# Second projection: fewer transposing copies on POOL in the first and middle rounds, and the next stage's first chunk loaded in the last round

## Chip, cores, metric

One core of a Trainium2 chip runs one program. The metric is device time in microseconds for one execution, as the median of three runs. The kernel has one launch, and all its work is on the five engines and the DMA engines of that core: PE (TensorE), DVE (VectorE), ACT (ScalarE), POOL (GpSimd) and SP (SyncE, which issues every DMA here).

## What is computed

`x` has 384 x 384 positions with 128 channels. Two layers follow each other, each on a group-normalised input with a residual. The change is in the second one.

```python
def _L1_conv_ref(pair, Wa, ba, Wb, bb):
    left = jnp.einsum('bikd,ed->bike', pair, Wa) + ba
    right = jnp.einsum('bkjd,ed->bkje', pair, Wb) + bb
    upd = jnp.einsum('bikd,bkjd->bijd', left, right)
    return pair + upd

x = x + _L0_conv_ref(_gn(x), ...)     # first layer
x = x + _L1_conv_ref(_gn(x), Wa, ba, Wb, bb)
```

Channels lie on the partitions in the projections. Every value that goes into a matmul is carried as two f16 halves, a rounded one and the residue that rounding left, so each product takes three matmuls.

## The kernel before

The stages run one after the other: statistics, first projection, first mixing (`mix` with `mix0_`), the join, then the second projection (`project1`) and the second mixing (`mix` with `mix1_`). The change touches the last two.

**`project1`** reads the joined activations `x1` from HBM, normalises them, splits them into halves, multiplies by Wa ("left") and Wb ("right") and stores both results as `a_parts` and `b_parts` in HBM. It walks nine squares of 128 x 128 positions, in ten **rounds**: round 0 does the left side of square 0, rounds 1 to 8 do the left side of square q and the right side of square q-1, and round 9, the last, does the right side of square 8. A square has 16 **units** of 8 rows (a unit is 128 x 1024 elements). A **step** `s` is 16 positions of one side, four batches `m`, each with its own PSUM bank. A step of the left side takes two units, so round 0 has 8 steps with two units each, rounds 1 to 8 have 16 steps with one new unit each, and round 9 has 8 steps with none.

What each engine does for a unit, in the lines of the profile:

- SP loads it into `x` (L1301, three buffers). The load of unit v+3 waits until the residue of unit v is made.
- ACT rounds it into `yh` (L1386, `split`, four buffers). The split of unit v waits on `turned` for unit v-4.
- DVE makes the residue `yl` (L1410).
- POOL makes a transposed copy of both for the right side, `yth<-yh` (L1366) and then `ytl<-yl` (L1369), and counts `turned` after the second.
- PE multiplies (L1352 to L1355). The left side reads `yh` and `yl`, and the right side of the following round reads `yth` and `ytl`; it waits until all 16 units of its square are turned.

For each batch ACT evacuates the rounded half from PSUM (L1396), DVE the residue (L1419), into one of three `stage` tiles. After two steps SP stores the tile (L1308, 2048 KB).

**`mix1`** multiplies, channel by channel, parts of `a_parts` with parts of `b_parts`, in 16 chunks of 8 channels. A chunk is eight loads (L771, 1152 KB each: four of `pb`, four of `pa`) into one of two buffers. Beside them run four-deep residual loads (L776, L788) and stores of the result (L786). PE's first matmul (L814) waits for all eight loads of chunk 0.

Each engine runs its own instruction list in order, and SP's DMAs all go to one hardware queue. At the end of `project1` SP waits until all stores have landed (L1329); only then does `mix1` issue its first load.

Of the kernel before, what the change touches and what calls it, by code (L numbers as in the profile page):

```python
# [704 lines left out]
def mix(nc, p, name, out, residual):  # L705
# [8 lines left out]
    with ExitStack() as ctx:  # L714
        sb = lambda n, s, d: ctx.enter_context(nc.sbuf_tensor(name + n, s, d))
        pa = [sb(f"pa{k}", [128, KT, N, 2, CH], F16) for k in range(2)]
        pb = [sb(f"pb{k}", [128, KT, NB, 2, CH, IB], F16) for k in range(2)]
        OR = 4
# [4 lines left out]
                for k in range(2)]  # L723
        loaded = [p.sem(f"{name}_parts_loaded{k}") for k in range(2)]
        mixed = p.sem(f"{name}_mixed")
# [32 lines left out]
        with nc.Block() as block:  # L758
            @block.sync
            def _(sp):  # L760
                def load(chunk, k, piece):
# [9 lines left out]
                    sp.dma_start(dst, src[chunk, :, :, at, :].rearrange("t p b n -> p t (b n)")).then_inc(loaded[k], 16)  # L771
                for piece in range(8):
                    load(0, 0, piece)
                if not sums:
# [450 lines left out]
def project1(nc, p):  # L1225
# [8 lines left out]
    with ExitStack() as ctx:  # L1234
# [4 lines left out]
        x = [sb(f"x{k}", [C, UR, 128], F32) for k in range(XR)]  # L1239
        yh = [sb(f"yh{k}", [C, UR, 128], F16) for k in range(YR)]  # L1240
        yl = [sb(f"yl{k}", [C, UR, 128], F16) for k in range(YR)]
        yth = [sb(f"yth{k}", [C, 128, 128], F16) for k in range(2)]
        ytl = [sb(f"ytl{k}", [C, 128, 128], F16) for k in range(2)]

# [5 lines left out]
        turning = p.sem("sq_turning")  # L1250
        turned = p.sem("sq_turned")
        projected = p.sem("sq_projected")
        v_hi = p.sem("sq_value_hi")
# [31 lines left out]
        def bank_of(n, right):  # L1285
            order = "p i (h c) -> p h c i" if right else "p i (h c) -> p i h c"
            return bank[n % 8][:, :, :].rearrange(order, c=CH)

        def split_in(s, left, right):

            if not left:
                return ()
            return (YR + s,) if right else (YR + 2 * s, YR + 2 * s + 1)

        with nc.Block() as block:
            @block.sync
            def _(sp):
# [7 lines left out]
                def store(q, k, g, right):  # L1305
# [3 lines left out]
                                 stage[k][:, :, :, :].rearrange("p h b n -> p h (b n)")).then_inc(stored[k], 16)  # L1309

                def load_ahead(v):

                    if v + XR < SQUARES * U:
                        sp.wait_ge(x_lo, v + 1)
                        load((v + XR) // U, (v + XR) % U)
# [4 lines left out]
                for q in range(SQUARES + 1):  # L1320
                    left, right = q < SQUARES, q > 0
                    for s, (g, r) in enumerate(steps(left, right)):
                        for v in split_in(s, left, right):
                            load_ahead(q * U + v)
                        if g % 2:
                            sp.wait_ge(v_lo, first_batch(q) + (s + 1) * B + LO0)
                            store(q - int(r), tile_of(q, s // 2)[0], g - 1, r)
                for k in range(SR):
                    sp.wait_ge(stored[k], 16 * (SQUARES * G // SR))  # L1329

            @block.tensor
            def _(pe):
                def body(q, k, left, right):
                    for s, (g, r) in enumerate(steps(left, right)):
                        wh, wl = (p.lbh, p.lbl) if r else (p.lah, p.lal)
                        if r and g == 0:
                            pe.wait_ge(turned, q * U)
                        for m in range(B):
# [21 lines left out]
            def _(pool):  # L1360
                def turn(q, k, u):

                    at = slice(u * UR, (u + 1) * UR)
                    pool.wait_ge(x_hi, q * U + (u + 1))
                    pool.sem_inc(turning, 1)
                    pool.tensor_copy(yth[k][:, :, at], yh[u % YR][:, :, :].rearrange("p r j -> p j r"))  # L1366
                    pool.wait_ge(x_lo, q * U + (u + 1))
                    pool.sem_inc(turning, 1)
                    pool.tensor_copy(ytl[k][:, :, at], yl[u % YR][:, :, :].rearrange("p r j -> p j r")).then_inc(turned, 1)  # L1369

# [9 lines left out]
            def _(act):  # L1380
                def split(q, u):
                    v = q * U + u
                    act.wait_ge(loaded[v % XR], (v // XR + 1) * 16)
                    if v >= YR:
                        act.wait_ge(turned, q * U + u - (YR - 1))
                    act.activation(yh[u % YR][:, :, :], x[v % XR][:, :, :], ACT.Copy, scale=p.st1[:, 0:1]).then_inc(x_hi, 1)  # L1386

                def body(q, k, left, right):
                    for s, (g, r) in enumerate(steps(left, right)):
                        tile, before = tile_of(q, s // 2)  # L1390
                        for m in range(B):
# [3 lines left out]
                            act.wait_ge(projected, first_batch(q) + (n + 1))  # L1395
                            act.activation(half_of(tile, g, r, 0, m), bank_of(n, r), ACT.Copy).then_inc(v_hi, 1)  # L1396
                            for j, u in enumerate(split_in(s, left, right)):
                                if m == 2 * j + 1 and q * U + u < SQUARES * U:
                                    split(q + u // U, u % U)
# [5 lines left out]
            def _(dve):  # L1405
# [7 lines left out]
                def body(q, k, left, right):  # L1413
                    for s, (g, r) in enumerate(steps(left, right)):
                        tile = tile_of(q, s // 2)[0]
                        for m in range(B):
                            n = s * B + m
                            dve.wait_ge(v_hi, first_batch(q) + (n + 1))
                            dve.tensor_tensor(half_of(tile, g, r, 1, m), bank_of(n, r), half_of(tile, g, r, 0, m),  # L1419
                                              ALU.subtract).then_inc(v_lo, 1)  # L1420
                            for j, u in enumerate(split_in(s, left, right)):
                                if m == 2 * j + 1 and q * U + u < SQUARES * U:
# [24 lines left out]
def build(nc, x, ln_vectors, W_proj, W_gate, W_ab, WaT, WbT, bias_ab, identity, centering, group_mean,  # L1447
# [9 lines left out]
    with ExitStack() as ctx:  # L1457
# [19 lines left out]
        with ExitStack() as early:  # L1477
# [29 lines left out]
            mix(nc, p, "mix0_", p.ab, None)  # L1507
            join0(nc, p, io)
        project1(nc, p)
        mix(nc, p, "mix1_", out, p.x1)  # L1510

# [33 lines left out]
```

## Time and profile before

| | us |
|---|---|
| median of 3 runs (lowest, highest) | 4302.11 (4301.3, 4303.75) |
| the profiled execution | 4307.13 |
| span in its trace, first to last instruction | 4305.4 |
| mean granted TensorE clock | 0.952 |

The profiled execution is one run of its own, so terms worked out from its rows are taken from its span, and the result is then set beside the median. In the trace `project1` lies between about 2795 and 3538 us, `mix1` from there to the end. An engine's "idle before" is the time it waited ahead of an instruction, and what ended that wait is named behind the arrow.

### The profile page before, as it was taken

To read this page: it belongs to the slowest core of one execution; us is meant where nothing else is said; L and a number is where in the kernel's file an instruction comes from. 1 tells how busy PE (TensorE), PEld (TensorE's weight loads), DVE (VectorE), ACT (ScalarE), POOL (GpSimd) and SP (SyncE) were. 2 spreads that over 40 slices of the span, in tenths; PEclk is the share of its full clock that TensorE was granted. 3 is DMA by queue.
4 is the path that set the end of the run, shared out by engine and by line. 5 is a ranking of instruction groups with operands and counts; after the bars stand their busy time and mean duration, and the time that the engine had idled before them with its cause. 6 is when DMAs were issued, how large, how long until landed. Compare 5 with 4: busy or idle time off the path is not lost. (4 is left out here: it accounts for less than half of the span.)

```text
span 4305.4 us, 83894 instructions
## 1 busy us (share of the span) xinstructions
PE 3601.4 (84%) x29669; PEld 2922.1 (68%) x29669; DVE 2875.2 (67%) x5124; ACT 2474.9 (57%) x3849; POOL 2395.8 (56%) x1223
## 2 busy tenths in 40 slices
PE   6995999999998799997688888767777767887887
PEld 3554888888887688886344444457777765676666
DVE  7985777777776466667788888768888862222222
ACT  5874777777776455554566666546666642222222
POOL 1114666666665455554688888799999940000000
PEclk9997999999999899998899999989999988998899
DMA  7774898989887999995888888579999989999998
GB/s 245 266 256 161 289 315 285 317 292 309 299 290 218 365 373 384 382 380 216 312 324 323 324 324 321 220 224 328 325 329 327 327 296 402 406 406 407 405 404 333
DMA packets 959421, 1367.90 MB, mean 318 GB/s; under 512 B 25082, under 2 KB 817076, under 8 KB 953140
## 3 DMA queue, kind: packets, MB, share of 16 engines
q1 hardware_dynamic: 959284, 1366.01, 89.9%
q8 instruction: 93, 1.52, 0.1%
q14 instruction: 44, 0.36, 0.0%
HBM read 834.48 MB, written 531.44 MB: 317 GB/s over the span
## 5 line engine op out<-in xcount | busy, mean ns | idle before, releaser
L814 PE MATMUL mix_bank<-mix_pb,mix_pa 128*128 128x384 f16 x2304 | 771.0, 335 | 236.3 <-DMA mix_pa<-a_parts 236.3
L815 PE MATMUL mix_bank<-mix_pb,mix_pa 128*128 128x384 f16 x2304 | 769.0, 334 | 0.0
L816 PE MATMUL mix_bank<-mix_pb,mix_pa 128*128 128x384 f16 x2304 | 768.7, 334 | 0.0
L643 PE MATMUL zset<-const_rows,pj_rt 128*128 128x256 f16 x2304 | 628.7, 273 | 45.1 <-DMA pj_rt<-norm_rows 45.1
L1352 PE MATMUL sqbank<-kap,half_ones 128*128 128x128 f16 x2304 | 512.7, 223 | 180.1 <-DVE sq_stage L1419 137.7
L645 PE MATMUL zset<-wh,pj_yh 128*128 128x256 f16 x2304 | 628.8, 273 | 0.0
L646 PE MATMUL zset<-wl,pj_yh 128*128 128x256 f16 x2304 | 628.7, 273 | 0.0
L647 PE MATMUL zset<-wh,pj_yl 128*128 128x256 f16 x2304 | 628.6, 273 | 0.0
L910 DVE SCALAR_TENSOR_TENSOR mix_o<-mix_bank,mix_res 128x384 f32<-128x384 f32 x384 | 206.5, 555 | 565.1 <-PE mix_bank L816 401.3
L697 DVE SCALAR_TENSOR_TENSOR zset<-zset,pj_sig 128x512 f32<-128x512 f32 x576 | 401.9, 699 | 267.6 <-ACT pj_sig L669 267.6
L814 PEld LDWEIGHTS mix_bank<-mix_pb,mix_pa 128*128 128x128 f16 x2304 | 332.5, 144 | 300.9 <-issue 241.8
L622 POOL TENSOR_TENSOR pj_yl<-x_rows,pj_yh 128x512 f16<-128x512 f32 x288 | 333.6, 1158 | 315.5 <-ACT pj_yh L657 315.5
L895 ACT ACTIVATE mix_res<-mix_res,mix_st 128x1152 f32<-128x1152 f32 x128 | 173.0, 1352 | 577.2 <-DMA mix_res<-x 577.2
L844 POOL TENSOR_TENSOR mix_S<-mix_S,mix_sq 128x1152 f32<-128x1152 f32 x128 | 340.4, 2660 | 286.2 <-ACT mix_sq L831 286.2
L669 ACT ACTIVATE pj_sig<-zset 128x512 f32<-128x512 f32 x576 | 342.8, 597 | 219.1 <-PE zset L647 180.7
L1369 POOL COPY sq_ytl<-sq_yl 128x1024 f16<-128x1024 f16 x144 | 424.7, 2949 | 0.0
L615 POOL TENSOR_TENSOR x_rows<-x_rows,r_rows 128x512 f32<-128x512 f32 x288 | 365.4, 1269 | 57.7 <-POOLq L232 57.7
L1131 POOL TENSOR_TENSOR join_x<-join_gate,join_x 128x1536 f32<-128x1536 f32 x96 | 331.7, 3455 | 85.7 <-DVE join_gate L1173 85.7
L816 PEld LDWEIGHTS mix_bank<-mix_pb,mix_pa 128*128 128x128 f16 x2304 | 332.9, 144 | 57.0 <-issue 11.3
L815 PEld LDWEIGHTS mix_bank<-mix_pb,mix_pa 128*128 128x128 f16 x2304 | 332.6, 144 | 55.4 <-issue 12.8
L858 DVE TENSOR_TENSOR mix_o<-mix_bank,mix_o 128x384 f16<-128x384 f32 x384 | 214.2, 558 | 232.2 <-ACT mix_sq L831 232.2
L1352 PEld LDWEIGHTS sqbank<-kap,half_ones 128*128 128x128 f16 x2304 | 229.0, 99 | 204.0 <-DVE sq_yl L1410 124.4
(228 smaller groups left out, 10071.9 us busy)
## 6 DMA issues: line engine op xcount, KB each, us to landing
mix_pb<-b_parts SPq DMA_DIRECT2D x128, 1152.0 KB, 10.3
mix_pa<-a_parts SPq DMA_DIRECT2D x128, 1152.0 KB, 12.9
x_rows<-in_x SPq DMA_DIRECT2D x24, 3072.0 KB, 14.9
r_rows<-r_full SPq DMA_DIRECT2D x24, 3072.0 KB, 18.8
a_parts<-pj_stage_a SPq DMA_DIRECT2D x72, 1024.0 KB, 5.2
b_parts<-pj_stage_b SPq DMA_DIRECT2D x72, 1024.0 KB, 9.0
ab_sum<-mix_o SPq DMA_DIRECT2D x128, 576.0 KB, 7.8
join_x<-in_x SPq DMA_DIRECT2D x96, 768.0 KB
```

The lines of the kernel that those rows point to most:

```text
L615: pool.tensor_tensor(at, at, r[k][:, t:t + QT, kt * 128:(kt + 1) * 128], ALU.mult).then_inc(normed, 1)
L643: pe.matmul(dst, lhsT=rt[k][:, t0 // QT, kt * 128:(kt + 1) * 128], rhs=p.const_rows[:, u, w], start=True, stop=False)
L645: pe.matmul(dst, lhsT=hi, rhs=p.wh[:, w], start=False, stop=False)
L646: pe.matmul(dst, lhsT=hi, rhs=p.wl[:, w], start=False, stop=False)
L647: last = pe.matmul(dst, lhsT=lo, rhs=p.wh[:, w], start=False, stop=True)
L669: act.activation(sig[:, n % 4, :, :], zset[n % 4][:, :, 0:C], ACT.Sigmoid, scale=1.0 / WS).then_inc(sig_done, 1)
L697: dve.scalar_tensor_tensor(out=value, in0=value, scalar=1.0 / WS, in1=sig[:, n % 4, :, :], op0=ALU.mult, op1=ALU.mult).then_inc(prod_done, 1)
L814: pe.matmul(dst, lhsT=a_hi, rhs=b_hi, start=(kt == 0), stop=False)
L815: pe.matmul(dst, lhsT=a_hi, rhs=b_lo, start=False, stop=False)
L816: last = pe.matmul(dst, lhsT=a_lo, rhs=b_hi, start=False, stop=(kt == KT - 1))
L1352: pe.matmul(dst, lhsT=p.half_ones[:, :], rhs=p.kap1[:, int(r), :], start=True, stop=False)
L1369: pool.tensor_copy(ytl[k][:, :, at], yl[u % YR][:, :, :].rearrange("p r j -> p j r")).then_inc(turned, 1)
```

## The change

Three parts, all in `project1` and in how `mix1` begins.

1. **Round 0.** POOL makes only the `yth` copies. The residue copies `ytl` of even units are made by ACT (after the evacuation of batch 0), those of odd units by DVE (after batch 2).
2. **Rounds 1 to 8.** POOL makes all `yth` copies and the `ytl` copies of three units in four; that of every fourth unit (3, 7, 11, 15) is made by ACT, after batch 3 of every fourth step.
3. **Round 9 and the start of `mix1`.** One tensor `parts0` holds the chunk-0 buffers `pa0` and `pb0` of `mix1`, and lies in memory during `project1`; `yh` and the odd `yth` and `ytl` buffers are put into the same space, since they are done with by then. After the second step of round 9 SP issues seven of the loads of chunk 0 (8.9 MB); the last one, 0.5 MB of `b_parts` that round 9 itself writes, follows when all stores have landed. `mix1` then skips its own loads of chunk 0.

Who waits for turned units (PE, ACT, SP) now waits for POOL's count and for the counts of the two others.

```diff
@@ mix
-        pa = [sb(f"pa{k}", [128, KT, N, 2, CH], F16) for k in range(2)]
+        early = residual is not None
+        pa = [p.pa0 if early and k == 0 else sb(f"pa{k}", [128, KT, N, 2, CH], F16) for k in range(2)]
...
-                for piece in range(8):
-                    load(0, 0, piece)
+                if not early:
+                    for piece in range(8):
+                        load(0, 0, piece)
@@ project1
-        yh = [sb(f"yh{k}", [C, UR, 128], F16) for k in range(YR)]
+        yh = [left_over(2 * HALF + k * UR * 128, UR * 128) for k in range(YR)]
...
+        def low_by(v):
+            if v < U:
+                return "act" if v % 2 == 0 else "dve"
+            return "act" if v % 4 == 3 else "pool"
+
+        def wait_turned(engine, v):
+            engine.wait_ge(turned, v)
+            for sem, who in ((low_by_act, "act"), (low_by_dve, "dve")):
+                done = sum(low_by(w) == who for w in range(v))
+                if done:
+                    engine.wait_ge(sem, done)
+
+        def turn_low(engine, copy, sem, v):
+            u = v % U
+            engine.wait_ge(x_lo, v + 1)
+            copy(ytl[(v // U) % 2][:, :, u * UR:(u + 1) * UR],
+                 yl[u % YR][:, :, :].rearrange("p r j -> p j r")).then_inc(sem, 1)
...
+                        if q == SQUARES and s == 1:
+                            sp.wait_ge(projected, first_batch(q))
+                            wait_turned(sp, SQUARES * U)
+                            for pair in range(first_batch(q) // (2 * B) - SR, first_batch(q) // (2 * B)):
+                                sp.wait_ge(stored[pair % SR], 16 * (pair // SR + 1))
+                            load_next_stage(False)
                 for k in range(SR):
                     sp.wait_ge(stored[k], 16 * (SQUARES * G // SR))
+                load_next_stage(True)
...
+                    if not alone:
+                        pool.wait_ge(x_lo, q * U + (u + 1))
+                        pool.sem_inc(turning, 1)
+                        copy = pool.tensor_copy(ytl[k][:, :, at], yl[u % YR][:, :, :].rearrange("p r j -> p j r"))
+                    copy.then_inc(turned, 1)
...
                             act.activation(half_of(tile, g, r, 0, m), bank_of(n, r), ACT.Copy).then_inc(v_hi, 1)
+                            if not right and m == 0:
+                                turn_low(act, lambda to, of: act.activation(to, of, ACT.Copy), low_by_act, 2 * s)
+                            if left and right and m == 3 and s % 4 == 0:
+                                turn_low(act, lambda to, of: act.activation(to, of, ACT.Copy), low_by_act, q * U + s + 3)
...
+                            if not right and m == 2:
+                                turn_low(dve, dve.tensor_copy, low_by_dve, 2 * s + 1)
```

On POOL, at the start of round 2, the units 0 to 3 of a square stood like this before (`yth0` and `ytl0` are the transposed buffers of even rounds, `yh0` to `yh3` and `yl0` to `yl3` the four split buffers):

```order
L1366 COPY sq_yth0<-sq_yh0 128x128x8
L1369 COPY sq_ytl0<-sq_yl0 128x128x8
L1366 COPY sq_yth0<-sq_yh1 128x128x8
L1369 COPY sq_ytl0<-sq_yl1 128x128x8
L1366 COPY sq_yth0<-sq_yh2 128x128x8
L1369 COPY sq_ytl0<-sq_yl2 128x128x8
L1366 COPY sq_yth0<-sq_yh3 128x128x8
L1369 COPY sq_ytl0<-sq_yl3 128x128x8
```

At the same place POOL's list is now this (`parts0` is where `yh` lies now; `x2` means two such rows in a row, the second of them that of unit 4):

```order
L1421 COPY sq_yth0<-parts0 128x128x8
L1425 COPY sq_ytl0<-sq_yl0 128x128x8
L1421 COPY sq_yth0<-parts0 128x128x8
L1425 COPY sq_ytl0<-sq_yl1 128x128x8
L1421 COPY sq_yth0<-parts0 128x128x8
L1425 COPY sq_ytl0<-sq_yl2 128x128x8
L1421 COPY sq_yth0<-parts0 128x128x8 x2
```

The copy of `yl3` is gone from POOL; seven copies stand where eight stood.

In step 1 of round 0 (banks 4 to 7) ACT's list is now the following, with the splits written as `parts0<-sq_x`:

```order
L1453 ACTIVATE sq_stage0<-sqbank4 128x4x16x8
L1455 ACTIVATE sq_ytl0<-sq_yl2 128x128x8
L1453 ACTIVATE sq_stage0<-sqbank5 128x4x16x8
L1443 ACTIVATE parts0<-sq_x0,st1 128x1024
L1453 ACTIVATE sq_stage0<-sqbank6 128x4x16x8
```

The L1455 row is new, ahead of the second evacuation. DVE's list for the same step is this:

```order
L1481 TENSOR_TENSOR sq_stage0<-sqbank4,sq_stage0 128x4x16x8
L1481 TENSOR_TENSOR sq_stage0<-sqbank5,sq_stage0 128x4x16x8
L1472 SCALAR_TENSOR_TENSOR sq_yl2<-sq_x0,st1,parts0 128x1024
L1481 TENSOR_TENSOR sq_stage0<-sqbank6,sq_stage0 128x4x16x8
L1316 COPY sq_ytl0<-sq_yl3 128x128x8
L1481 TENSOR_TENSOR sq_stage0<-sqbank7,sq_stage0 128x4x16x8
```

The L1316 row is new, between the evacuations of batch 2 and batch 3.

On SP, from the first store of round 9 to the first residual load of `mix1`, the list is now this:

```order
L1338 DMA b_parts<-sq_stage2 128x16x512
L1355 DMA parts0<-b_parts 128x6144 x2
L1355 DMA parts0<-b_parts 128x4096
L1355 DMA parts0<-a_parts 128x3x1536 x4
L1338 DMA b_parts<-sq_stage0 128x16x512
L1338 DMA b_parts<-sq_stage1 128x16x512
L1338 DMA b_parts<-sq_stage2 128x16x512
L1355 DMA parts0<-b_parts 128x2048
...
L779 DMA mix1_res0<-x1 128x3x384
```

Before, the four stores of round 9 followed each other, and eight loads of chunk 0 stood behind the last of them, ahead of the residual loads. Now seven loads stand behind the first store of round 9 and one behind the last.

## Rows read from the trace of the kernel before

**Rows 1.** The page of the whole execution, busy time of each engine.
```profile
PE 3601.4 (84%) x29669; PEld 2922.1 (68%) x29669; DVE 2875.2 (67%) x5124; ACT 2474.9 (57%) x3849; POOL 2395.8 (56%) x1223
```

**Rows 2.** Stages in time: busy us of each engine, clock, DMA share, GB/s.
```profile
2800.00:2885.00 85.00, 52.35 (x637) 48.89 (x638) 56.88 (x54) 38.72 (x54) 84.45 (x34) 0.76 0.67 200
...
3035.00:3110.00 75.00, 58.49 (x1006) 56.11 (x1004) 63.57 (x78) 48.29 (x78) 75.00 (x33) 1.00 1.04 326
...
3530.00:3564.00 34.00, 0.00 (x0) 0.00 (x0) 0.23 (x1) 0.23 (x1) 0.00 (x0) 0.55 0.93 347
...
3611.00:3658.00 47.00, 38.04 (x218) 31.43 (x217) 12.92 (x24) 11.04 (x9) 0.00 (x0) 0.90 1.05 404
```

**Rows 3.** Waits, 2886 to 3486 us: us in total, times, longest us.
```profile
ACT sq_yh L1386 <- POOL sq_ytl L1369: 217.9, 124, 2.7
```

**Rows 4.** Timeline of POOL, one middle unit and the last copy of the stage.
```profile
3035.30 2.00 POOL L1366 COPY sq_yth<-sq_yh 128x1024 f16<-128x1024 f16 x1
3037.24 2.96 POOL L1369 COPY sq_ytl<-sq_yl 128x1024 f16<-128x1024 f16 x1
3040.15 1.98 POOL L1366 COPY sq_yth<-sq_yh 128x1024 f16<-128x1024 f16 x1
...
3495.62 1.89 POOL L1369 COPY sq_ytl<-sq_yl 128x1024 f16<-128x1024 f16 x1
```

**Rows 5.** ScalarE line 1386, 2886 to 3486 us: duration ns min/median/max.
```profile
L1386 ACT ACTIVATE sq_yh<-sq_x,st x124: 1148/1149/1152, 2885.3 to 3481.2; 128x1024 f16<-128x1024 f32 x124
```

**Rows 6.** Timeline of DVE, one middle unit.
```profile
3036.64 1.74 DVE L1410 SCALAR_TENSOR_TENSOR sq_yl<-sq_x,st,sq_yh 128x1024 f16<-128x1024 f32 x1 [0.73 <-ACT sq_yh L1386]
3038.30 2.47 DVE L1419 TENSOR_TENSOR sq_stage<-sqbank,sq_stage 128x512 f16<-128x512 f32 x4
```

**Rows 7.** Instructions that write the residue sq_yl: duration ns min/median/max.
```profile
L1410 DVE SCALAR_TENSOR_TENSOR sq_yl<-sq_x,st,sq_yh x144: 1285/1734/2990, 2800.4 to 3482.4; 128x1024 f16<-128x1024 f32 x144
```

**Rows 8.** DMA, 2886 to 3486 us: issues (KB each, median us to landing).
```profile
q1 hardware_dynamic: 254436, 193.79, 102.5%
...
a_parts<-sq_stage SPq DMA_DIRECT2D x31, 2048.0 KB, 9.5
...
sq_x<-x SPq DMA_DIRECT2D x121, 512.0 KB, 6.6
```

**Rows 9.** DMA, 2848.5 to 2851.5 us, a store alone.
```profile
DMA packets 1189, 1.16 MB, mean 385 GB/s; under 512 B 14, under 2 KB 1189, under 8 KB 1189
```

**Rows 10.** DMA, 2797 to 2802 us, loads alone.
```profile
DMA packets 2898, 1.46 MB, mean 292 GB/s; under 512 B 44, under 2 KB 2898, under 8 KB 2898
```

**Rows 11.** DMA, 3512 to 3530 us: rate in 40 slices, last-round stores alone.
```profile
GB/s 355 341 353 339 353 348 348 348 184 41 11 319 330 323 339 355 346 355 348 353 346 353 348 344 164 59 39 332 328 325 350 350 350 348 350 353 350 353 353 346
```

**Rows 12.** Timeline of ACT: four evacuations of a middle unit; two round-0 splits.
```profile
3036.51 2.04 ACT L1396 ACTIVATE sq_stage<-sqbank 128x512 f16<-128x512 f32 x4
...
2808.48 1.15 ACT L1386 ACTIVATE sq_yh<-sq_x,st 128x1024 f16<-128x1024 f32 x1 [0.71 <-DMA sq_x<-x]
...
2875.67 1.15 ACT L1386 ACTIVATE sq_yh<-sq_x,st 128x1024 f16<-128x1024 f32 x1 [2.67 <-POOL sq_ytl L1369]
```

**Rows 13.** DVE groups by line: busy us, mean ns of one.
```profile
L882 DVE CAST mix_halves<-mix_S 128x1152 f16<-128x1152 f32 x2 | 1.5, 760 | 0.1
```

**Rows 14.** Timelines of DVE, SP and PE at the change of stages.
```profile
3529.54 0.69 DVE L1419 TENSOR_TENSOR sq_stage<-sqbank,sq_stage 128x512 f16<-128x512 f32 x1 [0.20 <-ACT sq_stage L1396]
...
3495.40 35.23 SPq L1308 DMA_DIRECT2D b_parts<-sq_stage  x5
3538.22 2.21 SPq L771 DMA_DIRECT2D mix_pb<-b_parts  x4
3540.48 9.51 SPq L771 DMA_DIRECT2D mix_pa<-a_parts  x4
...
3564.47 0.54 PE L814 MATMUL mix_bank<-mix_pb,mix_pa 128*128 128x384 f16 x1 [35.60 <-DMA mix_pa<-a_parts]
```

**Rows 15.** All loads of L1301 (512 KB each).
```profile
DMA to landing us min/median/max: 3.8/5.9/9.9
```

More of the change, by code:

```diff
@@ L715, in mix @@
         sb = lambda n, s, d: ctx.enter_context(nc.sbuf_tensor(name + n, s, d))
-        pa = [sb(f"pa{k}", [128, KT, N, 2, CH], F16) for k in range(2)]
-        pb = [sb(f"pb{k}", [128, KT, NB, 2, CH, IB], F16) for k in range(2)]
+        early = residual is not None
+        pa = [p.pa0 if early and k == 0 else sb(f"pa{k}", [128, KT, N, 2, CH], F16) for k in range(2)]
+        pb = [p.pb0 if early and k == 0 else sb(f"pb{k}", [128, KT, NB, 2, CH, IB], F16) for k in range(2)]
         OR = 4
@@ L723, in mix @@
                 for k in range(2)]
-        loaded = [p.sem(f"{name}_parts_loaded{k}") for k in range(2)]
+        loaded = p.mix1_loaded if early else [p.sem(f"{name}_parts_loaded{k}") for k in range(2)]
         mixed = p.sem(f"{name}_mixed")
@@ L1239, in project1 @@
         x = [sb(f"x{k}", [C, UR, 128], F32) for k in range(XR)]
-        yh = [sb(f"yh{k}", [C, UR, 128], F16) for k in range(YR)]
+        HALF = 128 * 128
+        left_over = lambda at, n: p.parts0[:, at:at + n].rearrange("p (r j) -> p r j", j=128)
+        yh = [left_over(2 * HALF + k * UR * 128, UR * 128) for k in range(YR)]
         yl = [sb(f"yl{k}", [C, UR, 128], F16) for k in range(YR)]
-        yth = [sb(f"yth{k}", [C, 128, 128], F16) for k in range(2)]
-        ytl = [sb(f"ytl{k}", [C, 128, 128], F16) for k in range(2)]
+        yth = [sb("yth0", [C, 128, 128], F16), left_over(0, HALF)]
+        ytl = [sb("ytl0", [C, 128, 128], F16), left_over(HALF, HALF)]
         stage = [sb(f"stage{k}", [128, NCH, 2, 2 * CH * IB], F16) for k in range(SR)]
@@ L1251, in project1 @@
         turned = p.sem("sq_turned")
+        low_by_act = p.sem("sq_low_turned_by_act")
+        low_by_dve = p.sem("sq_low_turned_by_dve")
         projected = p.sem("sq_projected")
@@ L1309, in store, with load_next_stage @@
                                  stage[k][:, :, :, :].rearrange("p h b n -> p h (b n)")).then_inc(stored[k], 16)
+                def load_next_stage(rest):
+                    last = 2 * G
+                    b_of = lambda kt, at: (p.pb0[:, kt, at, :, :, :].rearrange("p b q c i -> p (b q c i)"),
+                                           p.b_parts[0, kt, :, at, :].rearrange("p b n -> p (b n)"))
+                    if rest:
+                        jobs = [b_of(KT - 1, slice(last, p.NB))]
+                    else:
+                        jobs = [b_of(kt, slice(0, p.NB)) for kt in range(KT - 1)] + [b_of(KT - 1, slice(0, last))]
+                        for z in range(4):
+                            at = slice(z * (p.NB // 4), (z + 1) * (p.NB // 4))
+                            jobs.append((p.pa0[:, :, at.start * IB:at.stop * IB, :, :].rearrange("p t i q c -> p t (i q c)"),
+                                         p.a_parts[0, :, :, at, :].rearrange("t p b n -> p t (b n)")))
+                    for dst, src in jobs:
+                        sp.dma_start(dst, src).then_inc(p.mix1_loaded[0], 16)
                 def load_ahead(v):
@@ L1336, in body @@
                         if r and g == 0:
-                            pe.wait_ge(turned, q * U)
+                            wait_turned(pe, q * U)
                         for m in range(B):
@@ L1363, in turn @@
                     at = slice(u * UR, (u + 1) * UR)
+                    alone = low_by(q * U + u) != "pool"
                     pool.wait_ge(x_hi, q * U + (u + 1))
                     pool.sem_inc(turning, 1)
[L1366 to L1369, printed above, removed]
+                    copy = pool.tensor_copy(yth[k][:, :, at], yh[u % YR][:, :, :].rearrange("p r j -> p j r"))
+                    if not alone:
[3 more added lines that the diff above has]
+                    copy.then_inc(turned, 1)
                 def body(q, k, left, right):
@@ L1384, in split @@
                     if v >= YR:
-                        act.wait_ge(turned, q * U + u - (YR - 1))
+                        wait_turned(act, v - (YR - 1))
                     act.activation(yh[u % YR][:, :, :], x[v % XR][:, :, :], ACT.Copy, scale=p.st1[:, 0:1]).then_inc(x_hi, 1)
@@ L1508, in build @@
             join0(nc, p, io)
+        p.parts0 = sb("parts0", [128, 2 * KT * N * 2 * CH], F16)
+        half = KT * N * 2 * CH
+        p.pa0 = p.parts0[:, 0:half].rearrange("p (t i q c) -> p t i q c", t=KT, i=N, q=2)
+        p.pb0 = p.parts0[:, half:2 * half].rearrange("p (t b q c i) -> p t b q c i", t=KT, b=p.NB, q=2, c=CH)
+        p.mix1_loaded = [p.sem(f"mix1_parts_loaded{k}") for k in range(2)]
         project1(nc, p)
```

## Prediction

> **What bounds the kernel now.** I read the page first: PE is busy 84% of the span and no engine is full [rows 1], so a share over the whole says nothing of this stage. The table of stages does: in a middle round POOL is busy 75.00 of 75 us, DVE 63.57, PE 58.49 at a granted clock of 1.00 (its 2.4 GHz level), ACT 48.29, and the DMA engines show a share of 1.04 at 326 GB/s [rows 2]. In `mix1` the share is 1.05 at 404 GB/s with PE at 38 of 47 us [rows 2]: there the DMA engines set the pace. In the waits of the middle rounds ACT stands 124 times, 217.9 us in all, for POOL's `ytl` copy [rows 3], which is once per unit, 1.76 us each; no wait for a load is among the long ones. So POOL sets the pace of `project1`: a unit takes it 4.85 us, from 3035.30 to 3040.15 [rows 4], and 124 splits from 2885.3 to 3481.2 give 595.9 / 123 = 4.845 us per unit [rows 5].
>
> **Middle rounds: POOL's part.** A `ytl` copy took 2.96 us in the middle and 1.89 us at the end, after the last `yl` had begun at 3482.4 [rows 4, 7]. DVE's `yl` starts at 3036.64 inside POOL's first copy and lasts 1.74 instead of the 1.28 of its fastest case [rows 6, 7]: the two engines hold each other up, and 2.96 - 1.89 = 1.07 us of the `ytl` copy is DVE's turn. Taking a `ytl` copy away gives back 1.89, not 2.96, because `yl` is still made and lies on the next copy. Four units cost POOL 4 x 4.845 - 1.89 = 17.49, or 4.37 per unit.
>
> **Who is next.** DVE needs 2.47 + 1.74 = 4.21 per unit [rows 6]. ACT needs 2.04 + 1.15 [rows 12, 5] and a quarter of one transposing copy. The trace has no such copy on ACT; its bounds are 1.15, as for 1024 elements in L1386 [rows 5], and 1.89, as for the same pattern on POOL [rows 4]. I take 1.15, since it is the same engine. That makes 3.48 to 3.66 per unit, and the new instruction and the added semaphore waits cost nothing as long as ACT's 1.76 us of waiting per unit covers them; without that cover the copy would cost 1.15 / 4 = 0.29 per unit. PE needs 58.49 / 75 x 4.845 = 3.78. All are below 4.37.
>
> The DMA engines are not. A unit loads 512 KB (0.524 MB) and stores half of 2048 KB (1.049 MB) [rows 8]. A store alone ran at 385 GB/s in round 0 and at about 350 in round 9 [rows 9, 11], loads alone at 292 [rows 10]. One after the other that is 1.049 / 0.385 = 2.72 or 1.049 / 0.350 = 3.00, mean 2.86, and 0.524 / 0.292 = 1.80: 4.66 us per unit. The bounds: 102.5% of the engines now [rows 8] against 1.05 where they are full [rows 2] leaves 4.845 x 1.025 / 1.05 = 4.73; everything at 385 would need 1.573 / 0.385 = 4.09, so that POOL's 4.37 decides. I take 4.66, from the rows with the same packets. The middle gives 123 x (4.845 - 4.66) = **23 us**, between 14 (4.73) and 58 (4.37).
>
> **Round 0.** Splits run from 2808.48 to 2875.67 over seven steps [rows 12], 9.60 us a step, bound by POOL in the same way. POOL keeps two `yth` copies a step, 3.8 us. What takes its place is a chain between ACT and DVE, in the new order: after a split DVE makes `yl` (1.28) and evacuates batch 2 (2.47 / 4 = 0.62), then makes its `ytl` copy; ACT's second split waits for that copy (1.15); then come an evacuation (2.04 / 4 = 0.51), ACT's copy (1.15), an evacuation (0.51) and the next split (1.15). DVE's copy is not in the trace; its bounds are 0 and 1.28 (`yl`), and the nearest row is a one-input cast from SBUF to SBUF, 0.76 for 1152 elements [rows 13], so 0.68 for 1024. Without a collision the chain is 1.28 + 0.62 + 0.68 + 4.47 = 7.05. But POOL's `yth` copy starts when `yl` ends and lasts 1.89; if DVE's copy has to wait for it as `yl` does, 1.89 - 0.62 = 1.27 is added: 8.32. I take the collision, since the rows show one between these engines. Gain 7 x (9.60 - 8.32) = **9 us**; 18 without collision, none with a copy of 1.28 on DVE and 1.89 on ACT (9.66).
>
> The Trainium skill (SBUF — State Buffer, "Who interferes with whom") says that DVE and GpSimd share one pair of ports as an exclusive lock, that a DVE copy in a two-port mode takes it as well, and that whoever starts second is blocked for the whole instruction. The 1.07 us above agree with it for `yl`; no row shows it for a DVE copy. By this rule the term is 9, without it 18.
>
> **Round 9 and the start of `mix1`.** Now: the last evacuation ends at 3530.23, SP issues the first load of chunk 0 at 3538.22, PE starts at 3564.47 [rows 14]; in between the queue moves 347 GB/s [rows 2]. After the change the order on the queue is one store of round 9, 8.92 MB of chunk 0, three stores, then the last 0.52 MB. The seven loads wait for the stores of round 8, the last of which is issued at 3495.40 [rows 14] and lands 9.5 us later [rows 8], 3504.9; I say 3506. From there 8.39 MB of stores at 350 take 24.0 and 8.92 MB at 404 take 22.1: 3552. The last store was known to have landed 7.99 us after its data was ready, of which 2.10 / 0.350 = 6.0 is transfer, so 2.0 for receipt: 3554. The remaining load is as large as a load of `x`, 3.8 at best [rows 15], so PE starts at about 3558 instead of 3564.47: **6 us**. The bounds: 1 (two us later, 6.6 to land [rows 8]) and 12 (all at 404, two us earlier). What follows in `mix1` is bound by bytes, so its end moves as its start does. SP took 2.21 + 9.51 = 11.7 us to issue eight such loads [rows 14], and behind them and behind the new wait stand the other three stores of round 9, the second of which may go out late. That stalls no evacuation: three tiles serve four stores, and the one used twice is stored ahead of the seven loads. POOL's backlog at the end of round 8 gets shorter too; the queue hides that, as it waits for round 8's stores.
>
> **Sum.** 23 + 9 + 6 = 38. The span 4305.4 becomes 4267, the profiled 4307.13 becomes 4269. The median lies 5.0 below that profiled run, so I predict a median of **4264 us**.
>
> **Rivals.**
>
> A (forecast, 50%): DMA engines bound the middle rounds. With its own bounds 4250 to 4283.
>
> B (25%): loads and stores overlap better than one after the other and POOL stays the bound at 4.37: 57 + 9 + 6 = 72, 4230; with the best ends of the other terms 87, 4215. For it: no wait for a load now, and a load lands 6.6 us after issue with a median far below the three units it has. Against it: 292 against 385 GB/s.
>
> The Trainium skill (DMA: Bandwidth & Descriptors, "Specifications") puts line rate at transfers of 512 B and up, which the rows of `x` (128 f32) just reach. By this rule loads would run like stores and B would hold; the 292 GB/s of [rows 10] speak against it.
>
> C (19%): the queue is full already at 102.5%, and the middle gives only 0 to 8 us: 4279 to 4302, middle 4287.
>
> D (6%), slower: DVE becomes the bound. If each `yl` meets a POOL copy at its worst, 2.99 us [rows 7], DVE needs 2.47 + 2.99 = 5.46 per unit: 123 x 0.615 = 76 lost, 15 won elsewhere, 4363. It decides once `yl` takes over 4.845 - 2.47 + 15 / 123 = 2.50 on the mean; now it is 1.74, and with fewer POOL copies it should meet them less.
>
> **How the numbers follow.** 0.2% or 8.6 us is about what a measurement of this kernel can tell from no change. A, B and three quarters of C are faster by more than that (89%), the rest of C is the same and D slower: 89, 5 and 6%. The range leaves out D, the best ends of B and the upper end of C: 4222 to 4288.
>
> **What would show it.** Right: middle units at about 4.66 us, POOL with gaps of some 0.3 us per unit, ACT waiting for loads or stored tiles instead of POOL, DMA share 1.05 or more at about 338 GB/s; round 0 with about 8.3 us a step and DVE's L1316 copies begun late behind POOL; PE's first matmul of `mix1` about 28 us after the last evacuation, where it is 34.2 now. Wrong: POOL at 75 of 75 us with units of 4.4 (B), units of 4.8 with loads landing after 10 us or more (C), `yl` at 2.5 us or more (D), or a last store of round 9 that lands so late that PE starts no earlier.

## The result and the profile after

The changed kernel takes 4282.79 us (median of 7 runs, 4272.7 to 4288.0), the kernel before 4300.78 (7 runs): ratio 0.9955 [0.9946, 0.9965], 18 us faster. That is inside the range and faster, as forecast, but 19 us short of the forecast.

The profiled execution of after took 4286.78 us with a span of 4285.0. The stages ahead of `project1`, whose code is the same in all kernels here, differ from one execution to the next: ACT's first split began between 2784 and 2799 us in the profiles of this study. So profiles are compared from the first split to PE's first matmul of `mix1`: 765.25 us before, 745.14 after. Of these 20.1 us, 1.6 came by the 21st split, 13.7 in the 123 units up to the last split, 4.8 behind it.

The table of stages, two stretches of middle rounds [rows 2], columns as there (PE, PEld, DVE, ACT, POOL, clock, DMA share, GB/s):
```profile
3050.00:3200.00 150.00, 121.29 (x2081) 117.68 (x2080) 146.81 (x162) 112.66 (x168) 120.56 (x53) 0.99 1.06 332
3200.00:3350.00 150.00, 118.92 (x2047) 114.33 (x2045) 150.00 (x161) 113.78 (x170) 135.03 (x57) 1.00 1.08 339
```
POOL is no longer full, as forecast; but DVE now is, which was at 63.57 of 75. The DMA engines stand at 1.08, where `mix1` has 1.05, so two resources look full, and this table alone does not say which one bounds. DVE's 150 also holds time in which a `yl` only waits, as the rows below show.

The waits from 2886 to 3460 us (us in total, times, longest) [rows 3]:
```profile
PE sqbank L1406 <- DVE sq_stage L1481: 119.0, 96, 8.6
ACT parts L1443 <- DMA sq_x<-x: 112.3, 53, 4.7
...
POOL sq_yth L1421 <- PE sqbank L1409: 37.2, 4, 11.1
POOL parts L1421 <- PE sqbank L1409: 23.2, 3, 8.2
```
ACT's 124 waits for POOL are gone. In their place stand waits for loads, and a new one: POOL, now ahead of the others by the end of a round, waits 60.4 us in 7 times for PE to finish the old transposed tiles.

The line of `yl` in the middle rounds (duration ns min/median/max) [rows 7]; its mean is 2.39 us, where it was 1.74:
```profile
L1472 DVE SCALAR_TENSOR_TENSOR sq_yl<-sq_x,st,parts x124: 1267/2536/10092, 2882.1 to 3464.9; 128x1024 f16<-128x1024 f32 x124
```
Why it grew is seen where DVE's and POOL's timelines are laid side by side [rows 4, 6]. DVE:
```profile
3210.34 2.52 DVE L1472 SCALAR_TENSOR_TENSOR sq_yl<-sq_x,st,parts 128x1024 f16<-128x1024 f32 x1
3212.78 2.47 DVE L1481 TENSOR_TENSOR sq_stage<-sqbank,sq_stage 128x512 f16<-128x512 f32 x4
3215.18 2.53 DVE L1472 SCALAR_TENSOR_TENSOR sq_yl<-sq_x,st,parts 128x1024 f16<-128x1024 f32 x1
3217.63 2.47 DVE L1481 TENSOR_TENSOR sq_stage<-sqbank,sq_stage 128x512 f16<-128x512 f32 x4
```
POOL, the same time:
```profile
3209.79 1.99 POOL L1421 COPY parts<-parts 128x1024 f16<-128x1024 f16 x1
3211.70 3.00 POOL L1425 COPY parts<-sq_yl 128x1024 f16<-128x1024 f16 x1
3214.63 4.94 POOL L1421 COPY parts<-parts 128x1024 f16<-128x1024 f16 x2
3219.52 1.96 POOL L1425 COPY parts<-sq_yl 128x1024 f16<-128x1024 f16 x1
```
A `yl` that comes while POOL copies ends 1.08 us after that copy (3212.86 against 3211.78): it has waited, and POOL's next copy is 1.0 longer, as it waits in turn. Then DVE evacuates for 2.47 us, in which POOL ends one copy of 1.89 and is inside the next, and so on. From `yl` to `yl` it is 4.84 us, and 1.07 + 2 x 1.89 = 4.85, although ACT has made a `ytl` here (POOL makes two `yth` in a row from 3214.63). I call it the lockstep: while POOL is behind with its copies, each unit contains two POOL copies, whoever makes the others. The evacuations, which read PSUM, keep 2.47 throughout. The Trainium skill (SBUF — State Buffer, "Who interferes with whom") tells of such an exclusive lock, where the second one is blocked for the whole instruction; these rows agree with it.

One `yl` was shut out altogether. DVE and then POOL:
```profile
3033.72 10.09 DVE L1472 SCALAR_TENSOR_TENSOR sq_yl<-sq_x,st,parts 128x1024 f16<-128x1024 f32 x1
3043.73 2.47 DVE L1481 TENSOR_TENSOR sq_stage<-sqbank,sq_stage 128x512 f16<-128x512 f32 x4
```
```profile
3033.19 2.10 POOL L1425 COPY parts<-sq_yl 128x1024 f16<-128x1024 f16 x1
3035.09 2.06 POOL L1421 COPY parts<-parts 128x1024 f16<-128x1024 f16 x1
3036.95 2.06 POOL L1425 COPY parts<-sq_yl 128x1024 f16<-128x1024 f16 x1
3038.81 3.92 POOL L1421 COPY parts<-parts 128x1024 f16<-128x1024 f16 x2
3043.97 1.92 POOL L1425 COPY parts<-sq_yl 128x1024 f16<-128x1024 f16 x1 [1.25 <-DVE sq_yl L1472]
```
Five POOL copies, the first of them already running and the others begun after the `yl`, went by back to back before DVE got through; POOL's next copy had to wait for that `yl`. So this `yl` was held up for far longer than one instruction: 7.6 us lost against a common one. Without it the unit would be (582.26 - 7.6) / 123 = 4.67 us in place of 4.734. The profiles of the third and the seventh experiment have one such event of over 8 us too, those of the fourth, fifth, sixth and ninth none.

Round 0, the new copies of ACT and DVE (same columns as the `yl` line):
```profile
L1455 ACT ACTIVATE sq_ytl<-sq_yl x8: 1946/1964/1976, 2806.5 to 2872.1; 128x1024 f16<-128x1024 f16 x8
```
```profile
L1316 DVE COPY sq_ytl<-sq_yl x8: 2198/2213/2229, 2813.2 to 2878.6; 128x1024 f16<-128x1024 f16 x8
```
A step takes 9.17 us (splits at 2833.82 and 2842.98), where 8.32 was forecast and 9.60 was the time before; ACT's split waits 3.18 us for DVE's copy in each.

The start of `mix1` [rows 14], SP's queue and PE:
```profile
3483.57 7.52 SPq L1338 DMA_DIRECT2D b_parts<-sq_stage  x2
3495.49 3.14 SPq L1355 DMA_DIRECT2D parts<-b_parts  x3
3498.67 11.13 SPq L1355 DMA_DIRECT2D parts<-a_parts  x4
3509.85 19.67 SPq L1338 DMA_DIRECT2D b_parts<-sq_stage  x3
3539.82 0.35 SPq L1355 DMA_DIRECT2D parts<-b_parts  x1
...
3543.63 0.54 PE L817 MATMUL mix_bank<-parts 128*128 128x384 f16 x1 [32.86 <-DMA parts<-b_parts]
```
The order on the queue is the one foreseen. PE starts 31.5 us after the last evacuation (3512.13), not 28, and 34.2 before.

### The profile page after: what moved, and what is told of

Same layout as the page of the kernel before. It is cut to its first block and busy times, and to the rows that moved or that the text cites. A ratio compares the mean times of both kernels' runs of the same rounds, so it can differ in the third digit from the quotient of the medians.

```text
span 4285.0 us, 83996 instructions
## 1 busy us (share of the span) xinstructions
PE 3602.5 (84%) x29669; PEld 2923.8 (68%) x29669; DVE 2961.8 (69%) x5132; ACT 2545.5 (59%) x3889; POOL 2273.9 (53%) x1175
## 5 line engine op out<-in xcount | busy, mean ns | idle before, releaser
L817 PE MATMUL mix_bank<-mix_pb,mix_pa 128*128 128x384 f16 x1728 | 576.9, 334 | 130.2 <-DMA mix_pa<-a_parts 128.2
L818 PE MATMUL mix_bank<-mix_pb,mix_pa 128*128 128x384 f16 x1728 | 575.3, 333 | 0.0
L819 PE MATMUL mix_bank<-mix_pb,mix_pa 128*128 128x384 f16 x1728 | 575.1, 333 | 0.0
L817 PEld LDWEIGHTS mix_bank<-mix_pb,mix_pa 128*128 128x128 f16 x1728 | 249.2, 144 | 177.5 <-issue 129.0
L1481 DVE TENSOR_TENSOR sq_stage<-sqbank,sq_stage 128x512 f16<-128x512 f32 x576 | 360.2, 677 | 13.0 <-ACT sq_stage L1453 12.4
L833 ACT ACTIVATE mix_o<-mix_bank 128x384 f16<-128x384 f32 x384 | 188.3, 490 | 298.6 <-PE mix_bank L819 298.6
L1099 ACT ACTIVATE join_gate<-psz,vg 128x384 f32<-128x384 f32 x384 | 222.0, 578 | 229.2 <-PE psz L1049 229.2
```

What stands on the lines that cost most here:

```text
L817: pe.matmul(dst, lhsT=a_hi, rhs=b_hi, start=(kt == 0), stop=False)
L818: pe.matmul(dst, lhsT=a_hi, rhs=b_lo, start=False, stop=False)
L819: last = pe.matmul(dst, lhsT=a_lo, rhs=b_hi, start=False, stop=(kt == KT - 1))
```

## The experiments

Theory Q: the DMA queue bounds the middle rounds (what was forecast). Theory L: the lockstep of DVE and POOL does. What all runs measured; "stage" is first split to PE's first matmul of `mix1`, "unit" the mean of the 123 middle units, "yl" the mean of line `yl` in them, each from one profile, ratios with intervals from timed runs.

| | kernel | median us | ratio to before | stage us | unit us | yl us |
|---|---|---|---|---|---|---|
| | before | | 1 | 765.3 | 4.845 | 1.74 |
| | after | 4282.8 | 0.9955 [0.9946, 0.9965] | 745.1 | 4.734 | 2.39 |
| 1 | part three alone | 4294.9 | 0.9989 [0.9980, 0.9998] | 761.1 | 4.846 | 1.74 |
| 2 | parts one, three | 4289.0 | 0.9975 [0.9966, 0.9984] | 753.1 | 4.808 | 2.49 |
| 3 | parts two, three | 4283.1 | 0.9954 [0.9941, 0.9968] | 747.7 | 4.742 | 2.39 |
| 4 | after, round 0 by ACT and POOL | 4268.8 | 0.9923 [0.9909, 0.9937] | 725.0 | 4.678 | 2.37 |
| 5 | after, half loads | one run | | 738.5 | 4.670 | 2.38 |
| 6 | after, no wait at round start | one run | | 745.9 | 4.745 | 2.44 |
| 7 | after, straight copies in round 0 | one run | | 731.6 | 4.726 | 2.39 |
| 8 | 4, ACT every second copy | 4251.5 | 0.9883 [0.9860, 0.9905] | 717.5 | 4.638 | 2.13 |
| 9 | after, POOL after `yl` | 4278.6 | 0.9948 [0.9935, 0.9962] | 739.1 | 4.677 | 2.36 |
| 10 | 8, POOL after `yl` | 4245.0 | 0.9868 [0.9853, 0.9884] | 715.1 | 4.621 | 2.04 |
| 11 | 10, half loads | one run | | 697.8 | 4.455 | 2.15 |
| 12 | 11, no wait at round start | one run | | 688.7 | 4.381 | 2.09 |

**1 to 3: the parts alone.** In the first `low_by` gives "pool" for every unit, in the second for the middle ones, in the third for those of round 0; ACT's and DVE's calls of `turn_low` go with it. The second's edit:
```
-            return "act" if v % 4 == 3 else "pool"
+            return "pool"
...
-                            if left and right and m == 3 and s % 4 == 0:
...
-                                turn_low(act, lambda to, of: act.activation(to, of, ACT.Copy), low_by_act, q * U + s + 3)
```

> Part three of the change alone: the loads of chunk 0 go out in round 9; POOL makes every residue copy, as before. Both theories of the middle rounds (the DMA queue bounds them, or DVE and POOL taking turns does) expect units of 4.845 us and steps of 9.60 us in round 0, as before, and 79 to 80 us from the last split to PE's first matmul of the next stage, where it was 83.2 before. Time 3 to 5 us below before: about 4297. If instead nothing is left of the 4 us, the early loads only helped because POOL was done sooner.

> Parts one and three: round 0 with ACT and DVE making the residue copies, middle rounds with POOL making all. Round 0 steps of 9.17 us instead of 9.60, that is 3 us, of which the profile of the changed kernel showed at most 2 left at the start of round 1; middle units at 4.845 us. If round 0 is worth nothing, the time is that of the kernel with part three alone, within 2 us; if it is worth the 9 us that were forecast, it is 9 below it.

> Parts two and three: round 0 with POOL making all residue copies, every fourth one by ACT in the rounds between. If round 0's part is worth nothing, this is as fast as the whole change, ratio 0.9955 within 0.0005; if it is worth its 9 us, 9 us slower than the whole change, ratio 0.9975. Middle units near 4.73 us.

The first came out as expected: part three is worth 4.5 us timed, 4.2 in the stage. The third equals the whole change: beside the middle's part, round 0's adds nothing that shows (4283.1 against 4282.8), and the middle's is worth 4294.9 - 4283.1 = 12. In the second, round 0's part gives 6 us while POOL is still the bound, where the expectation left 2 to 3 for it: the middle unit fell to 4.808 as well. Its trace shows where. At the start of round 2 POOL waits once, 4.6 us, for PE, and two `yl` get through in 1.27 us; their units take 3.59 us, 2.5 us less for the two. (The splits, by which the table counts, gained 4.7 in 123 units, as ACT also ends further ahead of `yl`.) All others take 4.85 as before, although their `yl` now takes 2.5 us and POOL makes every copy. So the longer `yl` does not come from the copies that were moved, and by itself it lengthens no unit: DVE now spends in it the time that it stood idle before.

**4: round 0 without DVE's copy.**
```
-                return "act" if v % 2 == 0 else "dve"
+                return "act" if v % 2 == 0 else "pool"
...
-                            if not right and m == 2:
-                                turn_low(dve, dve.tensor_copy, low_by_dve, 2 * s + 1)
```


> The changed kernel with one edit in round 0: DVE's residue copies of odd units go back to POOL, ACT keeps those of even units. If POOL's copies (1.89 us each) and DVE's yl (1.07 us of each) take turns, a step costs 3 x 1.89 + 2 x 1.07 = 7.81 us, against 9.17 now: 9 us less, about 4274. If what is long is ACT's strided copy of 1.96 us and its chain with the splits, the step stays at 9 us or more and the time does not change.

The step fell to 7.50 us (seven steps from 2795.57 to 2848.05), and POOL, with three copies of a step, is full:
```profile
2800.00:2845.00 45.00, 27.82 (x411) 25.41 (x408) 37.09 (x38) 35.35 (x42) 45.00 (x18) 0.92 0.84 255
```
So with POOL making three copies of a step and DVE none, the round got shorter than with two on POOL and one on DVE. ACT's 1.96 us was not what held the step; DVE's copy, for which ACT's split waits, was. The change is 14 us behind this version.

**5: fewer bytes (Q against L).**
```
+                    rows = UR if q * U + u < XR else UR // 2
-                    sp.dma_start(x[k][:, :, :],
+                    sp.dma_start(x[k][:, 0:rows, :],
...
```


> The changed kernel, but from the fourth unit on a load brings half of the rows of x (256 KB in place of 512 KB); the other half of each tile keeps older values, so the output is not the reference's. A unit then moves 1.31 MB instead of 1.57. If the DMA queue bounds the middle rounds, the unit of 4.73 us falls to the next bound, 4.4 to 4.5 us, and ACT's waits for loads (112 us in 53 times) vanish. If DVE and POOL taking turns bounds them, the unit stays at 4.66 to 4.73 us, yl stays at 2.4 us on the mean and only ACT's waits change their releaser.

The same two stretches:
```profile
3050.00:3200.00 150.00, 118.82 (x2044) 114.20 (x2041) 150.00 (x161) 116.02 (x169) 135.04 (x57) 1.00 0.91 282
3200.00:3350.00 150.00, 119.22 (x2048) 114.62 (x2048) 150.00 (x160) 115.36 (x169) 135.04 (x57) 1.00 0.90 282
```
A sixth of the bytes is gone, the DMA share fell from 1.08 to 0.90 and ACT's waits for loads from 112 us to 27, yet in the second stretch DVE and POOL show the same busy times, and the unit is 4.670, what after has without its one long `yl`. Q falls: the waits for loads were slack behind DVE and POOL.

**6: POOL's wait at the start of a round.**
```
-                                    hi, lo = yth[1 - k][:, t, :], ytl[1 - k][:, t, :]
+                                    hi, lo = p.half_ones[:, :], p.half_ones[:, :]
...
-                        pool.wait_ge(projected, first_batch(q))
```


> The changed kernel, but PE's right products read a constant in place of the transposed tiles, so POOL needs no wait for PE at the start of a round (60 us in 7 times); the output is not the reference's. If POOL's catching up after that wait is what holds DVE up, yl falls from a mean of 2.39 to about 2.0 us and the unit to 4.66 us, where the queue is full, or to 4.4 if the queue isn't. If POOL's pauses are what lets DVE through, yl stays at 2.5 us and the unit at 4.7 us or more.

The second case: the unit is 4.745 and `yl` 2.44. What the pause does is seen in after, where POOL waits for PE at the start of a round. DVE:
```profile
3253.99 1.27 DVE L1472 SCALAR_TENSOR_TENSOR sq_yl<-sq_x,st,parts 128x1024 f16<-128x1024 f32 x1
...
3257.58 1.27 DVE L1472 SCALAR_TENSOR_TENSOR sq_yl<-sq_x,st,parts 128x1024 f16<-128x1024 f32 x1
```
POOL:
```profile
3258.08 2.63 POOL L1421 COPY sq_yth<-parts 128x1024 f16<-128x1024 f16 x1 [7.49 <-PE sqbank L1409]
```
Two `yl` start before POOL's first copy, and their units take 3.59 us by the ends of the `yl`. In rounds 5 to 7 the other units of a round take 4.85, so 16 units take 75.2 us, where they took 77.5. Rounds 2 to 8 have one such pair each: 14 x 1.26 = 17.6 us, less 7.6 for the long `yl`, is 10.0. From the end of the 21st `yl` to that of the last the trace shows 10.3 less than before. (The 13.7 us above are counted by the splits, and ACT, which no longer waits for POOL, ends the stage further ahead of `yl` than before.)

Without the pause POOL does not fall behind, and from round 3 on the units look different. DVE in the sixth:
```profile
3205.23 1.27 DVE L1469 SCALAR_TENSOR_TENSOR sq_yl<-sq_x,st,parts 128x1024 f16<-128x1024 f32 x1
...
3208.82 2.87 DVE L1469 SCALAR_TENSOR_TENSOR sq_yl<-sq_x,st,parts 128x1024 f16<-128x1024 f32 x1
...
3214.00 2.80 DVE L1469 SCALAR_TENSOR_TENSOR sq_yl<-sq_x,st,parts 128x1024 f16<-128x1024 f32 x1
...
3219.12 2.88 DVE L1469 SCALAR_TENSOR_TENSOR sq_yl<-sq_x,st,parts 128x1024 f16<-128x1024 f32 x1
```
The unit whose `ytl` ACT makes holds one POOL copy and takes 3.59 us. The three others hold two and take 5.11 to 5.20, as POOL begins the first of the two only after the `yl` has ended. The mean is (3.59 + 3 x 5.16) / 4 = 4.77 us, which is also that of all 123 by the ends of the `yl`. So here the removed copy does come back in every fourth unit, but the three others lose 0.3 us each. By the splits, 4.745 against the 4.67 of after without its long `yl`, the pause is worth 0.07 us per unit, some 9 us in all.

**7: what the transposing costs.**
```
+            if v < U:
+                to = ytl[0][:, u * UR:(u + 1) * UR, :]
...
```


> The changed kernel, but round 0's residue copies on ACT and DVE keep the order of the elements instead of transposing them, so the output is not the reference's. If the strided side is what made them 1.96 and 2.21 us, they take 1.15 us on ACT and 0.6 to 0.8 us on DVE, and the step falls from 9.2-9.4 to the 8.3 us that were forecast or, if DVE's copy then meets no POOL copy, to 7.1. If what is long is DVE waiting for POOL, DVE's copy stays near 2 us and the step above 8.8.

ACT's and DVE's copies from 2810 to 2858 us (busy us, mean ns):
```profile
L1321 DVE COPY sq_ytl<-sq_yl 128x1024 f16<-128x1024 f16 x8 | 12.8, 1604 | 0.0
...
L1459 ACT ACTIVATE sq_ytl<-sq_yl 128x1024 f16<-128x1024 f16 x7 | 7.3, 1045 | 0.0
```
ACT's copy falls from 1.96 to 1.04, DVE's from 2.21 to 1.60, the step to 7.63 (splits at 2833.97 and 2841.60). The strided access thus costs ACT 0.92 and DVE 0.61. The Trainium skill (SBUF — State Buffer, "Door 1: The DMA port swizzle") says that each access to another 16-byte line pays a penalty; both agree with it. Most of the rest of DVE's copy is waiting: in after POOL's copy from 2839.00 to 2841.99 ends 1.32 us after DVE's starts at 2840.67; here the overlap is 1.29.

**8 to 10: fewer POOL copies, POOL held back.** The eighth, on top of the fourth's edit:
```
-            return "act" if v % 4 == 3 else "pool"
+            return "act" if v % 2 else "pool"
...
-                            if left and right and m == 3 and s % 4 == 0:
+                            if left and right and m == 3 and s % 2 == 0:
...
-                                turn_low(act, lambda to, of: act.activation(to, of, ACT.Copy), low_by_act, q * U + s + 3)
+                                turn_low(act, lambda to, of: act.activation(to, of, ACT.Copy), low_by_act, q * U + s + 1)
```
The ninth and the tenth, POOL's first wait:
```
-                    pool.wait_ge(x_hi, q * U + (u + 1))
+                    pool.wait_ge(x_lo, q * U + (u + 1))
```


> The fourth experiment's kernel (POOL and ACT share round 0's residue copies), and in the middle rounds ACT makes every second residue copy instead of every fourth. POOL and DVE then need 1.07 + 1.5 x 1.89 = 3.9 us per unit, ACT 2.04 + 1.15 + 0.98 = 4.2. If the DMA queue bounds the unit, it stays at 4.66 us, and the time within 5 us of the fourth experiment's 4269. If POOL and DVE taking turns bounds it, it falls to 4.2 to 4.4 us and the time by 30 us or more.

> The changed kernel with one wait altered: POOL's first copy of a unit waits for that unit's yl, not only for its split, so POOL cannot run ahead. Theory of the lockstep: a yl that waits for the POOL copy in progress, then 2.47 us of evacuations in which POOL ends one copy of 1.89 us and begins the next, so that a unit lasts 1.07 + 2 x 1.89 = 4.85 us whenever POOL has work, whether or not ACT took a copy from it. With POOL held back, a unit whose second copy is ACT's leaves POOL idle when the next yl comes: 2.47 + 1.27 = 3.74 us for one unit in four, mean (3 x 4.85 + 3.74) / 4 = 4.57; no yl of 10 us; about 15 us less than the changed kernel, 4268. If the queue bounds the units at 4.66, nothing or at most 8 us is won. If POOL's later start is what counts, the units get longer, to 4.9 us.

> The kernel of the eighth experiment (ACT takes every second residue copy) with the same altered wait on POOL. By the lockstep every second unit lasts 3.74 us and the others 4.85: mean 4.30, yl at 1.9 us on the mean or less, unless the DMA queue stops it earlier, at 4.5 to 4.6 us with a share of 1.09 to 1.10. Time 4236 to 4240 if the queue stops it, 4210 if not.

The ninth missed: 4.677 instead of 4.57, and its time does not differ from that of the change beyond the noise. From round 2 on POOL starts each round late, by its wait for PE, and stays behind to its end, so it copies back to back whatever it waits for: two units of 3.59 and the rest of 4.85, as in after. Even in round 1, where POOL is held back as intended, every fourth unit takes 3.59 us but the others 5.11 to 5.19, mean 4.76; the expectation had 4.85 for them. The long `yl` is missing, but so it is in the fourth to sixth, which have the old wait. The eighth and tenth gained 17 and 24 us on the fourth by their medians, 7.5 and 9.9 by the stage in the profiles. The eighth lies between its two cases (4.638), so it does not tell them apart; the tenth is near the queue's case (4.621): DVE has slack (143 of 150) and the queue is at its fullest:
```profile
3050.00:3200.00 150.00, 121.24 (x2075) 117.53 (x2071) 143.53 (x162) 131.01 (x182) 100.88 (x50) 0.99 1.10 345
```
The tenth is the fastest of the kernels that leave nothing out, 56 us ahead of before and 38 ahead of the change.

**11 and 12: what bounds the tenth.** The edits of 5 and of 6.

> The same kernel, with half of each load of x left out from the fourth unit on (the output is not the reference's). If the queue bounds the tenth experiment, its unit falls here to about 4.3 us; if the engines bound it, the unit stays where it was, as it did for the changed kernel in the fifth.

> The eleventh experiment's kernel (half loads, ACT every second residue copy, POOL after yl), and PE's right products read a constant, so that POOL has no wait for PE at the start of a round (the output is not the reference's). If POOL's late start in each round is what keeps it behind, so that it copies back to back and every yl meets a copy, then here POOL is never behind: units with one POOL copy last 3.74 us, those with two 4.85, mean 4.30, where the eleventh had 4.455. If POOL's pause is only a time in which DVE runs free, as the sixth experiment had it for the changed kernel, the unit gets longer than 4.455.

With fewer bytes the unit falls from 4.621 to 4.455 at a DMA share of 0.95, so in the tenth the queue does bound. It does not reach the 4.3 expected: DVE is full again, as POOL starts each round late and the first units, but for two, take 4.85. Without the wait at round start the unit is 4.381, so here it is the late start that costs, and from round 2 on every unit shows which kind it is. DVE in the twelfth:
```profile
3212.83 1.27 DVE L1469 SCALAR_TENSOR_TENSOR sq_yl<-sq_x,st,parts 128x1024 f16<-128x1024 f32 x1
3214.03 2.47 DVE L1478 TENSOR_TENSOR sq_stage<-sqbank,sq_stage 128x512 f16<-128x512 f32 x4
3216.42 2.87 DVE L1469 SCALAR_TENSOR_TENSOR sq_yl<-sq_x,st,parts 128x1024 f16<-128x1024 f32 x1
3219.22 2.47 DVE L1478 TENSOR_TENSOR sq_stage<-sqbank,sq_stage 128x512 f16<-128x512 f32 x4
3221.61 1.27 DVE L1469 SCALAR_TENSOR_TENSOR sq_yl<-sq_x,st,parts 128x1024 f16<-128x1024 f32 x1
```
POOL there:
```profile
3214.27 2.01 POOL L1422 COPY sq_yth<-parts 128x1024 f16<-128x1024 f16 x1 [1.61 <-DVE sq_yl L1469]
3216.20 2.01 POOL L1426 COPY sq_ytl<-sq_yl 128x1024 f16<-128x1024 f16 x1
3219.46 1.99 POOL L1422 COPY sq_yth<-parts 128x1024 f16<-128x1024 f16 x1 [1.25 <-DVE sq_yl L1469]
```
From the end of one `yl` to that of the next it is 5.19 us with two POOL copies between and 3.59 with one (4.85 and 3.74 expected; mean 4.39 against 4.30).

## Why the prediction was right, and where it was not

**The result** was faster and in the range, by 18 us of the forecast 38. The three terms of the sum, 23 + 9 + 6, came out as 13.7 + 1.6 + 4.8 in the profile.

**POOL stops being the bound**: right in that POOL is no longer full. But its gaps do not come as the 0.3 us per unit that were forecast; they come mostly as one pause of 8.6 us in a round (60.4 / 7), and between the pauses POOL copies back to back. **The unit of 4.66 by the DMA queue**: the number came out (4.67 without the long `yl`), its reason did not, so that is luck. Several of the signs that were to show it right were there too (the DMA share, its GB/s, ACT waiting for loads), and they did not tell the two theories apart. The step that failed is "Who is next": DVE was put at 2.47 + 1.74 = 4.21 per unit and left out as a bound, and rival D has it that "with fewer POOL copies it should meet them less". Before, ACT's split waited for POOL, DVE idled 0.73 us per unit, and `yl` was held up for 0.47 us; once nothing held DVE back, `yl` ran into a copy in most units and took 2.53 in place of 1.27. Such a unit holds two POOL copies and takes 4.85, so the removed copy comes back almost only as POOL's pause at the next round's start. With the loads halved nothing moved, so that the estimate one after the other, 2.86 + 1.80, was not tested by this kernel; the tenth, where the queue bounds, runs 4.62.

**Rival D** named the right mechanism, and its point of decision kept it from being slower: `yl` 2.39 on the mean, below 2.50. (By start to start the records overlap, 4.85 for 2.47 + 2.53, so the point lies nearer 2.6.) Neither D nor the sum reckoned with a `yl` that is shut out for several copies; in the profile one such `yl` cost 7.6 us, most of the gap between the middle's 13.7 and the forecast 23.

**Round 0**: forecast 9, measured 1.6. ACT's copy was taken as 1.15 and took 1.96, above its bound of 1.89; DVE's as 0.68 + 1.27 = 1.95 and took 2.21. The chain with these is 8.32 + 0.81 + 0.26 = 9.39, measured 9.17. The collision was rightly sized (1.32). The values taken failed since their rows (a split on ACT, a cast on DVE) do not transpose, and POOL's transposing copy was no upper bound for ACT's.

**Start of `mix1`**: forecast 6, measured 4.2 where it was the only edit; within its bounds of 1 to 12. PE started 31.5 us after the last evacuation where 28 was forecast: the first loads of chunk 0 went out 16.6 us ahead of that evacuation (3495.49 against 3512.13), and the forecast had the queue free for them 24 us ahead (3506 against 3530.23). **B** is out: POOL is no longer full, and the unit is 4.73, not 4.37. **C** had the queue full, and what was full was slack.

**What stays open**: why POOL passes a waiting `yl` several times in some rounds and not in others, which of the timed runs had such a long `yl`, and why the stages ahead of `project1` vary by up to 15 us between executions; the trace shows one execution of each kernel.

## What to carry to other kernels

Where two engines exclude each other, taking work from one does not shorten the other's waits while the first still has a queue of work; lay both timelines side by side and count how many instructions of the one fall between two of the other. The time an engine spends shut out counts as busy in the profile, so a full engine may still be waiting. A full DMA share beside a full engine settles nothing: leave out bytes and see whether the period moves. A copy that transposes is priced from a row that transposes on the same engine, or not at all.

## What the runs showed of the hardware

DVE's SBUF-to-SBUF `yl` was held up for five POOL copies in a row, four of which began after it (10.09 us for 1.27 of work). The evacuations, which read PSUM, were not delayed beside the same copies: in the middle rounds one took 0.67 to 0.69 us in every profile. The f16 copy of 1024 elements per partition took 1.96 us on ACT when it transposed and 1.04 straight. In the tenth experiment the queue went to a share of 1.10 at 345 GB/s with loads and stores mixed, above the 326 GB/s of before [rows 2].
